# Sixteen-head attention: head rows moved out of strips of 32 by DMA, and an output projection over two chunks of 128 rows, not four

## The edit

The bank with the strips is copied into one of two new tiles `strips`. Four DMAs for each quad then move the 16 context rows of each head into `atn`, two quads filling its 128 rows. `atn` has 8 slices, not 16. The reciprocals are spread over 16 rows for each head, not 32; normalise runs once for two quads; each output tile is the sum of two chunks, and the output weights lose their zero rows.

```diff
-  sp.dma_start(rs[g % 2][:], atn[HD:P:STRIP, g, :]...).then_inc(sums_loaded[g % 2], DMA)
+  sp.dma_start(rs[g % 2][:], strips[g % 2][HD:P:STRIP, :]...).then_inc(sums_loaded[g % 2], DMA)
+
+  def move_rows(g):
+      if g >= 4:
+          sp.wait_ge(atn_done, g // 2 - 1)
+      for i in range(GH):
+          sp.dma_start(atn[HALF * (g % 2) + HD * i:HALF * (g % 2) + HD * (i + 1), g // 2, :],
+                       strips[g % 2][STRIP * i:STRIP * i + HD, :]).then_inc(rows_moved[g % 4], DMA)

   def spread_recips(g):
-      if g >= 2:
-          sp.wait_ge(atn_done, g - 1)
-      sp.dma_start(bc[g % 2][:], k.recips[g]....broadcast_to([GH, STRIP, S])).then_inc(recips_loaded[g % 2], DMA)
+      if g >= 4:
+          sp.wait_ge(atn_done, g // 2 - 1)
+      sp.dma_start(bc[g // 2 % 2][HALF * (g % 2):HALF * (g % 2 + 1), :], k.recips[g]....broadcast_to(
+          [GH, HD, S])).then_inc(recips_loaded[g % 4], DMA)
...
           if g >= 1:
               gather_sums(g - 1)
+              move_rows(g - 1)
           if g + 1 < QUADS:
               place_maxima(g + 1)
...
       gather_sums(QUADS - 1)
+      move_rows(QUADS - 1)
       store_recips(QUADS - 1)
       spread_recips(QUADS - 1)
...
-  def normalise(g):
-      pool.wait_ge(recips_loaded[g % 2], DMA * (g // 2 + 1))
-      pool.tensor_tensor(atn[:, g, :], atn[:, g, :], bc[g % 2][:], ALU.mult).then_inc(atn_done, 1)
+  def normalise(j):
+      for g in (2 * j, 2 * j + 1):
+          pool.wait_ge(recips_loaded[g % 4], DMA * (g // 4 + 1))
+          pool.wait_ge(rows_moved[g % 4], GH * DMA * (g // 4 + 1))
+      pool.tensor_tensor(atn[:, j, :], atn[:, j, :], bc[j % 2][:], ALU.mult).then_inc(atn_done, 1)
...
-  if n % TPB == 1 and n >= 2 * TPB + 1:
-      normalise(n // TPB - 2)
-  normalise(QUADS - 1)
+  if n % (2 * TPB) == TPB + (2 if mask else 1) and n > 2 * TPB:
+      normalise(n // (2 * TPB) - 1)
+  normalise(QUADS // 2 - 1)
...
-  pe.wait_ge(atn_done, GROUPS * (t // TPB + 1))
+  pe.wait_ge(atn_done, DC * (t // TPB + 1))
...
-  for g in range(GROUPS):
-      mm = pe.matmul(ps_st[:, t % GH, 0:D], atn[:, GROUPS * (t // TPB) + g, ...], w_out[:, g, :], start=g == 0, stop=g == GROUPS - 1)
+  for c in range(DC):
+      mm = pe.matmul(ps_st[:, t % GH, 0:D], atn[:, DC * (t // TPB) + c, ...], w_out[:, c, :], start=c == 0, stop=c == DC - 1)
...
   def evacuate(g):
       act.wait_ge(av_done, TPB * (g + 1))
-      act.copy(atn[:, g, :], ps_av[:]).then_inc(av_evac, 1)
+      if g >= 2:
+          act.wait_ge(sums_loaded[g % 2], DMA * (g // 2))
+          act.wait_ge(rows_moved[(g - 2) % 4], GH * DMA * ((g - 2) // 4 + 1))
+      act.copy(strips[g % 2][:], ps_av[:]).then_inc(av_evac, 1)
```

More of the change, by code:

```diff
@@ L405, in attention_core @@
         nmT = [st.sb(f"nmT{u}", [P, MROWS * GH * TPB], BF16) for u in range(2)]
+        strips = [st.sb(f"strips{u}", [P, S]) for u in range(2)]
         rs = [st.sb(f"rs{u}", [P, CHUNK]) for u in range(2)]
@@ L408, in attention_core @@
         bc = [st.sb(f"bc{u}", [P, S]) for u in range(2)]
+        HALF = GH * HD
         bob = st.sb("bob", [P, D])
@@ L418, in attention_core @@
         const_loaded, w_loaded = st.sem("const_loaded"), st.sem("w_loaded")
-        maxima_loaded, sums_loaded, recips_stored, recips_loaded = ([st.sem(f"{n}{u}") for u in range(2)] for n in (
-            "maxima_loaded", "sums_loaded", "recips_stored", "recips_loaded"))
+        maxima_loaded, sums_loaded, recips_stored = ([st.sem(f"{n}{u}") for u in range(2)] for n in (
+            "maxima_loaded", "sums_loaded", "recips_stored"))
+        recips_loaded, rows_moved = ([st.sem(f"{n}{u}") for u in range(4)] for n in ("recips_loaded", "rows_moved"))
         s_full, max_done, split_step, maxima_ready, st_full, exp_done, diag_done, v2_done = (st.sem(n) for n in (
@@ L447, in gather_sums @@
                         sp.wait_ge(recip_done, g - 1)
-                    sp.dma_start(rs[g % 2][:], atn[HD:P:STRIP, g, :].rearrange("i (c e) -> i c e", e=CHUNK)).then_inc(sums_loaded[g % 2], DMA)
+                    sp.dma_start(rs[g % 2][:], strips[g % 2][HD:P:STRIP, :].rearrange("i (c e) -> i c e", e=CHUNK)).then_inc(sums_loaded[g % 2], DMA)
+                def move_rows(g):
[4 more added lines that the diff above has]
+                                     strips[g % 2][STRIP * i:STRIP * i + HD, :]).then_inc(rows_moved[g % 4], DMA)
                 def store_recips(g):
@@ L455, in spread_recips @@
                     sp.wait_ge(recips_stored[g % 2], DMA * (g // 2 + 1))
-                    if g >= 2:
-                        sp.wait_ge(atn_done, g - 1)
-                    sp.dma_start(bc[g % 2][:], k.recips[g].rearrange("(i c) e -> i (c e)", i=GH).unsqueeze(1).broadcast_to(
-                        [GH, STRIP, S])).then_inc(recips_loaded[g % 2], DMA)
+                    if g >= 4:
+                        sp.wait_ge(atn_done, g // 2 - 1)
+                    sp.dma_start(bc[g // 2 % 2][HALF * (g % 2):HALF * (g % 2 + 1), :], k.recips[g].rearrange("(i c) e -> i (c e)", i=GH).unsqueeze(1).broadcast_to(
+                        [GH, HD, S])).then_inc(recips_loaded[g % 4], DMA)
                 sp.dma_start(bob[:], bo).then_inc(const_loaded, DMA)
@@ L466, in _ @@
                 load(3)
-                sp.dma_start(w_out[:], wo).then_inc(w_loaded, DMA)
+                sp.dma_start(w_out[:], wo.rearrange("(c p) n -> p c n", p=P)).then_inc(w_loaded, DMA)
                 for g in range(QUADS):
@@ L569, in project_out @@
                     if t % TPB == 0:
-                        pe.wait_ge(atn_done, GROUPS * (t // TPB + 1))
+                        pe.wait_ge(atn_done, DC * (t // TPB + 1))
                     if t >= GH:
                         pe.wait_ge(out_evac, t - GH + 1)
-                    for g in range(GROUPS):
-                        mm = pe.matmul(ps_st[:, t % GH, 0:D], atn[:, GROUPS * (t // TPB) + g, (t % TPB) * P:(t % TPB + 1) * P],
-                                       w_out[:, g, :], start=g == 0, stop=g == GROUPS - 1)
+                    for c in range(DC):
+                        mm = pe.matmul(ps_st[:, t % GH, 0:D], atn[:, DC * (t // TPB) + c, (t % TPB) * P:(t % TPB + 1) * P],
+                                       w_out[:, c, :], start=c == 0, stop=c == DC - 1)
                     mm.then_inc(out_full, 1)
@@ L687, in attention_layer @@
         vp = sb(ctx, "vp", [P, B * GROUPS, TPB, GH, STRIP])
-        w_out = sb(ctx, "w_out", [P, GROUPS, D])
+        w_out = sb(ctx, "w_out", [P, DC, D])
         qs = [sb(ctx, f"qs{u}", [P, GH, S], BF16) for u in range(2)]
@@ L1066, in grouped_experts_stage @@
             ht = st.sb("ht", [P, FC, GS])
-        back = k.ATN.rearrange("p g n -> p (g n)").rearrange("p (n d) -> p n d", d=D)
+        back = k.BOTH.rearrange("p g n -> p (g n)").rearrange("p (n d) -> p n d", d=D)
         banks = st.ps("banks", [P, HB, NW, 512 // NW])
@@ L2306, in build @@
         k.XNT = norm[:, TILES * D:].rearrange("p (c n) -> p c n", c=DC)
-        k.ATN = norm[:].rearrange("p (g n) -> p g n", g=B * GROUPS)
+        k.ATN = norm[:, 0:TILES * D].rearrange("p (g n) -> p g n", g=B * DC)
+        k.BOTH = norm[:].rearrange("p (g n) -> p g n", g=2 * B * DC)
         k.tg = ctx.enter_context(nc.sbuf_tensor("tg", [P, 8], F32))
@@ L2359, in heads @@
         return full.reshape(D, D)
[L2361 to L2365, removed]
     def T(x):
@@ L2386, in lay_out @@
               f"b{layer}q": columns(n[p + "bq"]), f"b{layer}k": columns(n[p + "bk"]), f"b{layer}v": all_rows(n[p + "bv"]),
-              f"w{layer}o": strips(n[p + "Wo"]), f"b{layer}o": all_rows(n[p + "bo"])}
+              f"w{layer}o": n[p + "Wo"], f"b{layer}o": all_rows(n[p + "bo"])}
     p = "L1_xattn_"
     a |= {"w1q": heads(n[p + "Wq"]), "w1k": heads(n[p + "Wk"]), "w1v": heads(n[p + "Wv"]), "zero_col": columns(zero),
-          "zero_rows": all_rows(zero), "w1o": strips(T(n[p + "Wo"])), "b1o": all_rows(n[p + "bo"])}
+          "zero_rows": all_rows(zero), "w1o": T(n[p + "Wo"]), "b1o": all_rows(n[p + "bo"])}
     a |= more_layout(n, all_rows, columns, T)
```

## The program it belongs to

```python
q = split_heads(queries @ Wq + bq); k = split_heads(keys @ Wk + bk); v = split_heads(values @ Wv + bv)
scores = einsum('bhqd,bhkd->bhqk', q, k) * SCALE     # H = 16, HD = 16, S = 512, B = 4
probs = softmax(where(mask, scores, neg), axis=-1)   # l3x: a term log(tril * 1e-9 + 1e-9) in place of the mask
ctx = einsum('bhqk,bhkd->bhqd', probs, v)
x = x + tanh(gate) * (merge_heads(ctx) @ Wo + bo)    # Wo is 256 x 256
```

## The kernel as it stood

| | us |
|---|---|
| time, median of 3 runs | 2628.32 (2626.41 to 2629.09) |
| profiled execution: its own time | 2622.43 |
| profiled execution: span | 2620.7 |
| output projection (L574), TensorE busy, in each of l0x, l1x, l3x | 27.9 |
| normalise (L494), GpSimd busy: l0x, l1x, l3x | 20.4, 20.4, 20.2 |
| core of l0x, 135 to 335: TensorE / VectorE / ScalarE busy of 200 | 196.87 / 138.67 / 115.79 |
| core of l3x, 2110 to 2319: TensorE / VectorE / ScalarE busy of 209 | 180.93 / 174.62 / 128.39 |

### Profiler output for the unedited kernel

How to read it: one execution, slowest core, us unless ns; L and a number is a source line. 1 busy time by engine, 2 the same in 40 slices (tenths; PEclk the granted TensorE clock), 3 DMA queues, 4 the chain that set the end, 5 groups by cost and what they waited for, 6 DMA issues and landing times. The chain is left out here.

```text
span 2620.7 us, 38515 instructions
## 1 busy us (share of the span) xinstructions
PE 2049.3 (78%) x11962; PEld 1391.1 (53%) x12006; DVE 1758.2 (67%) x4105; ACT 1082.0 (41%) x1794; POOL 762.3 (29%) x686
## 2 busy tenths in 40 slices
PE   6899964997799974237947839999994788883788
PEld 3233343885233342227845729999994423352677
DVE  5777647776677744763243658888887599944675
ACT  3355521003255532023314237777773356630344
POOL 2110000002210003315511015555552355524424
PEclk9799987998799996658978969999997899996899
DMA  4332207105433200023331034555553423305862
GB/s 150 111 75 68 47 10 292 61 0 179 157 70 69 59 18 6 4 72 100 132 109 58 1 144 177 192 214 193 214 195 133 159 72 78 71 17 186 297 201 63
DMA packets 164027, 291.95 MB, mean 111 GB/s; under 512 B 40496, under 2 KB 130352, under 8 KB 157232
## 3 DMA queue, kind: packets, MB, share of 16 engines
q1 hardware_dynamic: 142336, 160.68, 20.4%
q0 software_dynamic: 21552, 129.58, 13.7%
HBM read 215.21 MB, written 74.19 MB: 110 GB/s over the span
## 5 line engine op out<-in xcount | busy, mean ns | idle before, releaser
L1186 PE MATMUL l2f_e_banks<-l2f_e_xT,l2f_e_w1p 128*128 128x256 f32 x2208 | 270.1, 284 | 1.8 <-DVE l2f_e_w1p L1359 1.8
L1186 PEld LDWEIGHTS l2f_e_banks<-l2f_e_xT,l2f_e_w1p 128*128 128x128 f32 x2208 | 267.9, 193 | 2.2 <-issue 2.2
L925 PE MATMUL l0f_e_po<-l0f_e_w_parts,l0f_e_x_parts 128*128 128x512 f32 x768 | 175.8, 392 | 44.5 <-DVE l0f_e_w_parts L953 44.5
L630 DVE CUSTOM_DVE_ANT_0 l1x_a_junk<-l1x_a_s,l1x_mb 128x512 bf16<-128x512 f32 x256 | 164.7, 688 | 60.6 <-PE l1x_a_s L530 60.6
L630 DVE CUSTOM_DVE_ANT_0 l0x_a_junk<-l0x_a_s,l0x_mb 128x512 bf16<-128x512 f32 x256 | 164.8, 688 | 58.0 <-PE l0x_a_s L530 58.0
L925 PEld LDWEIGHTS l0f_e_po<-l0f_e_w_parts,l0f_e_x_parts 128*128 128x128 f32 x768 | 145.2, 189 | 75.1 <-issue 44.9
L605 ACT ACTIVATE l0x_a_prob<-l0x_a_st 128x1024 f32<-128x1024 f32 x128 | 130.8, 1026 | 114.4 <-PE l0x_a_st L545 113.5
L605 ACT ACTIVATE l1x_a_prob<-l1x_a_st 128x1024 f32<-128x1024 f32 x128 | 130.8, 1026 | 114.4 <-PE l1x_a_st L545 113.5
L634 DVE TENSOR_REDUCE l3x_a_maxes<-l3x_a_s 128x1 f32<-128x512 f32 x256 | 158.2, 681 | 24.8 <-PE l3x_a_s L530 24.8
L605 ACT ACTIVATE l3x_a_prob<-l3x_a_st 128x1024 f32<-128x1024 f32 x128 | 126.2, 1024 | 94.8 <-PE l3x_a_st L542 94.8
L1365 DVE TENSOR_TENSOR l2f_e_ht<-l2f_e_hidden,l2f_e_ht 128x256 fp32r<-128x256 f32 x184 | 163.2, 896 | 1.4 <-ACT l2f_e_ht L1247 0.5
(11 more groups left out here) (569 smaller groups left out, 4600.7 us busy)
## 6 DMA issues: line engine op xcount, KB each, us to landing
leaf_x<-l0f_e_zero SPq DMA_DIRECT2D x12, 1024.0 KB, 27.6
l3f_t_xg<-leaf_x SPq DMA_DIRECT2D x21, 512.0 KB
leaf_y<-l3f_t_y SPq DMA_DIRECT2D x21, 512.0 KB, 3.9
l3f_t_table<-tleaf SPq DMA_DIRECT2D x3, 3080.0 KB, 12.2
l1f_w<-e1rows SPq DMA_DIRECT2D x8, 1024.0 KB, 5.0
norm<-back SPq DMA_DIRECT2D x16, 512.0 KB, 7.0
qk_parts<-l0x_p_parts POOLq DMA_DIRECT2D x16, 384.0 KB
l0x_qs<-qk_parts SPq DMA_DIRECT2D x96, 64.0 KB, 3.1
```

What stands on the lines that cost most here:

```text
L630: dve.tensor_tensor_reduce(out=junk[:, T % 2, :], in0=ps_s[:, T % SBANKS, :], in1=mb[:, (g // GROUPS * TPB if per_row else 0) + qt, :], sc ...
L925: mm = pe.matmul(po[:, t % BANKS, :], x_parts[:, xp, c, t * P:(t + 1) * P], w_parts[u][:, wp, c, :], start=n == 0 and c == 0, stop=n == le ...
L1186: mm = pe.matmul(ph[n][:, s % HB, 0:BW], w1p[:, wp, c, n, j, :], xT[u][:, xp, c, b * BW:(b + 1) * BW], start=i == 0 and c == 0, stop=i == ...
```

## Expected

The prediction took TensorE alone to set the pace in the output projection at the end of each core. Its terms, -41.7 + 1.5 + 1 = -39.2 us, gave 2589 us, range 2584 to 2602.

## Timing with the edit

New time over old: 0.9863, so faster.

The changed kernel takes 2592.53 us (median of 4 runs, 2590.43 to 2593.59), the kernel before 2628.7 in the same sessions. The ratio is 0.9863, 95% interval 0.9848 to 0.9879: 36 us less, between 32 and 40. The forecast was 2589 us, 2584 to 2602.

The account below looks back on a forecast made before the run.

Parts of the forecast that it names:

- The gain: Output projection of three attention layers: half the matmuls go, 13.9 us less in each, 41.7 us in all.
- the shorter normalise: Halved normalise on GpSimd: frees time that few waits needed, so no term in the sum.
- The wait for the last normalise: End of each layer's core: moves push the reciprocals' store by about 0.3 us; 0.5 us waiting allowed per layer, 1.5 in all.
- The moves during the core: SyncE's queue in l3x: four moves per quad, about 1.9 us, fit into 2.36 us idle; 1 us allowed for late maxima.
- The rival named there: Moves cost 0.66 us each, SyncE paces the quads: 2.6 us for each of 48 unhidden, 2713 us; chance of slower 0.04.

## Review

### Why the prediction was nearly right, and which step failed

The kernel got faster by 36 us because the output projection of three attention layers needs half the matmuls, and TensorE alone set the pace there: from first to last matmul each fell from 27.5 us to between 13.9 and 15.2. With half of the quads left out of the projection, and nothing else changed, the kernel took 2582.53 us, a ratio of 0.983 to before; the whole change has 0.9863. The moves of rows took 9.7 us of the gain back in l3x's core.

Point by point:

- **The gain.** Forecast: 13.9 us less for each projection, 41.7 in all, since VectorE's work on the tiles fits underneath. With the projection alone halved they lost 13.6, 13.7 and 13.4 us, and in l0x of the changed kernel VectorE was busy for 11.2 us beside TensorE's 14.3. The mechanism is right and the size within some 0.3 us for each. The gain did not need the shorter normalise, which the forecast put at nothing: the kernel with the projection alone halved had the old one.
- **The wait for the last normalise.** Forecast: 0.5 us for each layer, 1.5 in all. TensorE waited 1.28 us in l0x, 0.24 in l1x and next to nothing in l3x, 1.5 in all. That the sum fits is in part luck, as its parts don't: from the gather's issue to the store's the four moves added 1.0 us, not 0.3, and the spread was issued 3.1 us after that store in l0x (2.1 and 1.7 in l1x and l3x) where it had been 1.4; against that the spread over half the rows gave 1.1 us back in l0x (3.6 us from its issue to normalise, not 4.7).
- **The moves during the core: the step that failed.** The forecast said that in l3x the four moves should fit into the 2.36 us in which SyncE stood idle ahead of the row maxima, and allowed 1 us. They cost 9.7 us: l3x's core went from 210.9 to 220.6 us. Two things were off. The price of a move was taken from the loads, 0.47 us each, though the gather (0.59) and the maxima (0.66) were dearer; a move took 0.62, so four take 2.5 us and not 1.9. What makes the issue of a load cheaper is not shown: the spread of the reciprocals comes out of DRAM as the loads do, and its issue took 0.59. And SyncE's idle time was not to spare: it waited for the maxima 37.2 us over 15 quads, 2.5 each, which is all that the four moves take. With nothing left over, every delay goes into the next quad. Before, one quad's maxima followed the last one's after 13.5 to 13.6 us each time; after, nine of 14 such intervals took 13.5 to 14.1 us, and five, in which load issues, the stored reciprocals or ScalarE's copy came late, took 14.5 to 15.5 and hold 7.7 of the 9.6 us lost.
- **The rival named there**, that SyncE would come to pace the quads, at 2.6 us for each of all 48, is what happened, but in l3x only, and at 9.7 / 16 = 0.6 us for each quad, because most of the issues did fall into idle time. In l0x and l1x it didn't: one quad of l0x took 14.86 us from gather to gather, one of l3x took 13.5 before, and SyncE's round in l3x now needs 13.7 to 14.1 where nothing comes late. TensorE's waits for late maxima grew in l0x too, from 1.5 to 5.9 us, but its core didn't: 234.5 us before and 232.9 after. There SyncE still waits for ScalarE's copy, 24.2 us in all:

```profile
SPq L451 <- ACT l0x_a_strips L628: 24.2, 11, 6.8
```

That it is the issues, and neither their order nor their bytes, three runs show. With the moves issued behind the maxima l3x's core took 219.8 us and the wait went over to VectorE. With moves of a single row it took 220.9. With one move for each quad, not four, it took 211.0, and the kernel 2583.93 us. Nor did other transfers land later: l3x's loads took 2.8 and 2.7 us from issue to landing (medians), 2.9 and 3.5 before.

In numbers: -39.2 us from the three projections, their waits included, and +9.7 from l3x's core make -29.5; the spans differ by 28.7. The other stretches nearly cancel: the one between l1x's projection and l3x's core, whose instructions the change leaves alone, is 4.5 us longer after (1136.5 and 1141.0; 1139.5 with the projection alone halved), the cores of l0x and l1x are 3.1 us shorter together. The timed medians differ by 36.2, since the one profiled execution of before was 6 us faster than its median and that of after 1 us slower. So the steps as measured add up to some 10 us less than the 39.2 forecast; that the median came out only 3 us from the forecast is in part luck.

The Trainium skill, "DMA: Bandwidth & Descriptors", section "Issuing engines are not separate DMA queues", says that starting DMAs from several engines only saves sequencer time, "which is usually small relative to the DMA itself". In this trace it isn't small: an issue of a move took SyncE 0.62 us whether it moved sixteen rows or one, beside a median of 1.9 us from the issue of a move in l3x to its landing. 23 issues, 12.6 us in all, fill a quad of 14.0, and that sequencer time is what l3x's core came to wait for. Whether issuing the moves from another engine would win the 9.7 us back is not shown.

### What to carry to other kernels

Price a DMA twice: the transfer, and the time that its issue takes on the queue's engine. Take that price from the row of the most similar transfer, or work with the dearest as well: here four moves are 1.9 us by the loads and 2.6 by the maxima, and 2.5 were measured. Then add up that engine's whole round against the shortest period in which it has to be done. Where the round comes out equal to the period the engine has become the limit: reordering its issues only chooses who waits, and the idle time that took up late issues and landings is gone. Fewer issues helped here (one move for each quad, not four), smaller transfers with the same count did not. Fewer transfers that move all the rows were not tried.

### What was not expected

A move of one row (2 KB) takes as long to issue as one of sixteen rows (32 KB): 2.46 and 2.47 us for four. And the spread of the last quad came later behind the small store of its reciprocals when moves went ahead of that store: with the four moves of sixteen rows 3.11, 2.13 and 1.68 us from issue to issue in l0x, l1x and l3x, with four moves of one row 2.63, 2.38 and 1.66, and in the kernel before 1.40 to 1.41 in each. Why it varies so between the layers stays open.
